# Hyperbolic attention heads computed in [query, key] tiles, with the row minimum as bias of the last Exp

**Profile.** One profiled execution on the slowest core, in us unless ns is written; L12 is line 12 of the kernel. 1 busy time (PEld: TensorE's weight loads), 2 busy tenths in 40 slices (PEclk: granted clock), 3 DMA queues, 4 the chain that ended last, 5 costly groups with the idle time before them and its releaser, 6 DMA issues.

```text
span 262.6 us, 3614 instructions; the slowest of 8 cores (255.2 to 262.6 us)
## 1 busy us (share of the span) xinstructions
PE 178.7 (68%) x1099; PEld 78.9 (30%) x1114; DVE 195.6 (74%) x435; ACT 180.7 (69%) x190; POOL 152.1 (58%) x133
## 2 busy tenths in 40 slices
PE   0186240465796988978868477786856879985873
PEld 0132130132231443222424113222223223742662
DVE  2656863585989678987888989878998985346755
ACT  8513542082379997896898899699767599984241
POOL 9752638806307689657395563936704439876522
PEclk9997855575577799988999955999998899999599
DMA  6215056555510000000000000000000000000002
GB/s 128 59 25 95 17 138 206 178 150 150 135 36 5 0 0 4 0 0 2 1 1 2 0 0 3 0 1 0 2 1 1 3 0 0 2 0 0 1 2 80
DMA packets 6356, 9.39 MB, mean 36 GB/s; under 512 B 886, under 2 KB 5342, under 8 KB 5762
## 3 DMA queue, kind: packets, MB, share of 16 engines
q1 hardware_dynamic: 6338, 9.16, 13.2%
HBM read 6.82 MB, written 2.24 MB: 35 GB/s over the span
## 4 chain that ended last, share of the span: by engine, by line
PE 36%; DVE 30%; ACT 9%; DMA 9%; issue 7%; POOL 4%; SPq 4%; POOLq 0%; another core or an unknown queue 0%; DVEq 0%; ACTq 0%
DVE mx L1047 10%; PE psO L643 8%; PE psS L631 5%; DMA KA<-k_parts 5%; PE psM L690 5%; DVE Rt L974 4%; PE psM L746 3%; PE psM L618 3%; PE psM L671 3%; PE psM L737 2%; ACT Pt L798 2%; DMA x<-x 2%; PE psM L663 2%; PE psM L693 2%; DVE Ut L967 2%
## 5 line engine op out<-in xcount | busy, mean ns | idle before, releaser
L798 ACT ACTIVATE Pt<-psS 128x1024 f32<-128x1024 f32 (+2 forms) x60 | 53.8, 938 | 28.0 <-PE psS L634 21.2
L1047 DVE TENSOR_REDUCE mx<-psM 128x1 f32<-128x512 f32 (+3 forms) x96 | 59.0, 653 | 11.2 <-PE psM L693 6.6
L690 PE MATMUL psM<-KA,QA 128*128 128x512 bf16 (+3 forms) x111 | 37.3, 367 | 21.8 <-DVE mx L1047 12.1
L471 POOL TENSOR_TENSOR Rt<-Rt,mB 128x2048 f32<-128x2048 f32 (+3 forms) x11 | 39.3, 3580 | 16.3 <-ACT Rt L819 9.4
L631 PE MATMUL psS<-QA,KA 128*128 128x512 bf16 (+3 forms) x141 | 38.8, 358 | 2.1 <-ACT Pt L798 1.6
L460 POOL TENSOR_TENSOR Rt<-Rt,early 128x2048 f32<-128x2048 f32 (+1 forms) x5 | 20.4, 4087 | 25.7 <-ACT Rt L807 25.6
L464 POOL TENSOR_SCALAR Rt<-Rt,rcv 128x512 f32<-128x512 f32 (+3 forms) x36 | 23.0, 638 | 16.7 <-ACT Rt L811 14.4
L643 PE MATMUL psO<-Pt,V 128*32 128x512 f32 (+3 forms) x288 | 31.5, 531 | 0.3 <-ACT Pt L798 0.3
L690 PEld LDWEIGHTS psM<-KA,QA 128*128 128x128 bf16 x120 | 12.2, 105 | 49.2 <-DVE mx L1047 29.2
L663 PE MATMUL psM<-QA,KA 128*128 128x512 bf16 (+3 forms) x45 | 15.2, 390 | 15.4 <-DMA KA<-terms 8.7
L803 ACT ACTIVATE Rt<-Rt 128x2048 f32<-128x2048 f32 (+3 forms) x12 | 17.7, 1491 | 8.2 <-DVE Rt L974 8.2
(11 more groups left out here) (147 smaller groups left out, 344.1 us busy)
## 6 DMA issues: line engine op xcount, KB each, us to landing
QA<-q_parts SPq DMA_DIRECT2D x12, 192.0 KB
KA<-k_parts SPq DMA_DIRECT2D x12, 192.0 KB
q_parts<-sp SPq DMA_DIRECT2D x2, 384.0 KB, 5.6
k_parts<-sp SPq DMA_DIRECT2D x2, 384.0 KB, 5.9
x<-x SPq DMA_DIRECT2D x2, 256.0 KB, 4.5
w_sb<-w SPq DMA_DIRECT2D x2, 256.0 KB, 3.3
Rt<-consts SPq DMA_DIRECT2D x1, 384.0 KB, 6.5
out<-x SPq DMA_DIRECT2D x1, 256.0 KB, 2.5
```

Of the source, the lines that this page charges most:

```text
L471: engine.tensor_tensor(tile(k), tile(k), mB[:, :, t0 - HALF * c:t0 - HALF * c + w], ALU.subtract).then_inc(sub_done[place("shift", k)], 1)
L690: last = nc.tensor.matmul(o, queries(s, P * tb, P), KA[:, kh, s, 0:kn], start=True, stop=not diag, skip_group_check=True)
L798: nc.scalar.activation(Pt[:, n % PR, hr[0]:hr[1], 0:w], scores_of(i, hr[1] - hr[0], w), ACT.Exp).then_inc(s_free[i % 2], 1)
L1047: nc.vector.tensor_reduce(mx[:, kh, i0:i0 + ns, tb], misc(u)[:, 0:ns * kn].rearrange("p (s k) -> p s k", s=ns), AX.X, ALU.max).then_inc(fr ...
```

**Old kernel.**

- median of three runs: 261.61 us (260.92 to 264.75)
- profiled execution, its own time: 264.38 us
- span of its slowest core: 262.6 us
- TensorE busy: 178.7 us (68%)
- VectorE busy: 195.6 us (74%)
- ScalarE busy: 180.7 us (69%)
- GpSimd busy: 152.1 us (58%)
- chain that ended last: TensorE 36%, VectorE 30%, ScalarE 9%, DMA 9%

**Reference program.**

```python
def _hyp_attn(q, k, v, curv):
    eps = 1e-06
    tq = jnp.sqrt(1.0 / curv + jnp.sum(q * q, axis=-1, keepdims=True))
    tk = jnp.sqrt(1.0 / curv + jnp.sum(k * k, axis=-1, keepdims=True))
    inner = jnp.einsum('bhtd,bhsd->bhts', q, k) - tq * jnp.swapaxes(tk, -1, -2)
    arg = jnp.maximum(-curv * inner, 1.0 + 1e-07)
    dis = jnp.sqrt(1.0 / curv) * jnp.arccosh(arg)
    scores = 1.0 / (eps + dis) + _causal_bias(q.shape[-2], k.shape[-2], q.dtype)
    return jnp.einsum('bhts,bhsd->bhtd', jax.nn.softmax(scores, axis=-1), v)
```

**Patch.** The hyperbolic scores are computed once, as [query, key]: a step is 128 queries by up to 512 keys for four heads. The clamp that takes the scores out of PSUM also accumulates each row's minimum, which is stored as one more column of the tile (masked keys carry 2^31 from a mask matmul) and so goes through the same functions; negated, it is the bias of the last Exp, which is issued per head. The second set of score products, the maxima's own chain, the shift and the diagonal select go. The probabilities are transposed in blocks of 128 by 128 on TensorE (`pt`), copied out of PSUM by VectorE or ScalarE (with a 0/1 mask on the diagonal) and multiplied with `V` per block. v(v+2) becomes a square, with -1 as bias of the Ln; squares, additions and distances are placed per step on GpSimd, VectorE or ScalarE. The order list is another one throughout.

```diff
+HSTEPS = [(tb, kh) for tb in range(NB) for kh in range(tb // HB + 1)]
+def hspan(k):
+
+    tb, kh = HSTEPS[k]
+    diag = kh == tb // HB
+    w = P * (tb % HB + 1) if diag else HALF
+    return w, w + diag, diag
...
-    kind("max_h", *[u for c in halves for u in MAX_HYP[c]])
-    for name in ("hm_u", "hm_root", "hm_dist", "hm_split", "mth"):
-        kind(name, *halves)
-    kind("mb", *[("mb", c, h) for c in halves for h in range(N_HYP)])
...
-a_stats*2 a_norm*2 fills xT qkv*4 n_power square xT n_root qkv*2 n_scale qkv*2 split*2 part*2 w_abs n_term square
-n_term hterm w_tern n_power n_root load n_scale w_tot split*2 part hterm part hs*5 fill*2 hv hs max_h*5 hs h_ln max1*3
...
+hv a_stats a_norm a_stats fills xT qkv*4 square n_power a_norm n_root n_scale split*2 part*2 n_term w_abs xT hterm
+qkv*4 square n_power n_scale n_root load split*2 hs*3 h_ln h_root load hv*2 fill hterm w_tot fill*2 hs*3 n_term max1*2
...
-    "add_root": [0, 1, 0, 0, 0, 0, 0, 0, 0, 0, 1, 0],
-    "distance": [0, 0, 0, 0, 0, 0, 0, 1, 1, 1, 0, 0],
-    "shift": [0, 0, 0, 0, 0, 1, 0, 0, 0, 0, 0, 0],
+    "square": [2, 1, 2, 1, 2, 1, 0, 2, 0, 0, 0, 0],
+    "add_root": [1, 0, 1, 0, 0, 0, 0, 0, 1, 0, 1, 1],
+    "distance": [0, 1, 0, 2, 1, 0, 2, 0, 0, 2, 0, 0],
+    "pt": [0, 0, 0, 0, 0, 1, 0, 1, 0, 0, 0, 0, 0, 0, 0, 0, 0, 0, 0, 0, 0, 0, 1, 0, 0, 1, 0, 0, 0, 0, 0, 1, 0, 1, 0, 0],
 }
-ON_VECTOR = {what: [bool(v) for v in where] for what, where in CHOICE.items()}
+PLACES = {"square": ("pool", "vector", "scalar"), "add_root": ("pool", "vector"),
+          "distance": ("pool", "vector", "scalar"), "pt": ("vector", "scalar")}
...
+        def square(e, engine, k):
+
+            reached(e, misc_full, tile_read(k - RR))
+            for u in [u for u in UNITS if u[:2] == ("hs", k)][-2:]:
+                evacuated(e, u)
+            e.nop(nofuse=True)
+            engine.tensor_tensor(tile(k), xtile(k), xtile(k), ALU.mult).then_inc(sq_done[place("square", k)], 1)
...
-        def shift(engine, k):
-
-            t0, w, _ = span(k)
-            c = STEPS[k][0]
-            engine.tensor_tensor(tile(k), tile(k), mB[:, :, t0 - HALF * c:t0 - HALF * c + w], ALU.subtract
-                                 ).then_inc(sub_done[place("shift", k)], 1)
...
+                        last = nc.tensor.matmul(o, queries(slot, P * tb, P), KA[:, kh, slot, 0:w],
+                                                start=True, stop=not diag, skip_group_check=True)
+                        if diag:
+                            last = nc.tensor.matmul(o[:, w - P:w], identb, mask_x, start=False, stop=True,
+                                                    skip_group_check=True)
                     last.then_inc(misc_full, 1)
+                elif what == "pt":
+                    tb, s = HBLOCKS[u[1]]
+                    k = HSTEPS.index((tb, s // HB))
+                    c0 = P * (s % HB)
+                    e.wait_ge(hp_ready, k + 1)
+                    transposes(u, [tile(k)[:, h, c0:c0 + P] for h in range(N_HYP)])
...
-                    weighted_sum(Rt[:, k % RR, :, :], HYP_GROUP, k, hpv_done)
+                    j = u[1]
+                    tb, s = HBLOCKS[j]
+                    evacuated(e, ("pt", j))
...
+                if place("square", k) == "scalar":
...
+                    nc.scalar.activation(tile(k), xtile(k), ACT.Square).then_inc(sq_done["scalar"], 1)
+                pass_done(e, sq_done, "square", k)
+                nc.scalar.activation(tile(k), tile(k), ACT.Ln, bias=negone[:, :]).then_inc(h_ln, 1)
...
+                if place("distance", k) == "scalar":
+                    e.wait_ge(h_cosh, k + 1)
+                    e.wait_ge(curv_root, 1)
+                    for h in range(N_HYP):
+                        last = nc.scalar.activation(tile(k)[:, h, :], tile(k)[:, h, :], ACT.Ln, bias=epsb[:, :],
+                                                    scale=rcv[:, h:h + 1])
+                    last.then_inc(h_lnd, 1)
...
+                if diag:
+                    e.wait_ge(score_ready, k + 1)
+                    nc.scalar.activation(nm[:, HSTEPS[k][0], :], tile(k)[:, :, w], ACT.Identity, scale=-1.0
+                                         ).then_inc(nm_ready, 1)
...
-                nc.scalar.activation(tile(k), tile(k), ACT.Exp).then_inc(hp_ready, 1)
+                tb = HSTEPS[k][0]
+                w = hspan(k)[0]
+                e.wait_ge(nm_ready, tb + 1)
+                for h in range(N_HYP):
+                    t = tile(k)[:, h, 0:w]
+                    last = nc.scalar.activation(t, t, ACT.Exp, bias=nm[:, tb, h:h + 1])
+                last.then_inc(hp_ready, 1)
+
+            def block_out(u):
+                computed(e, u)
+                reached(e, hpv_done, u[1] - NPT + 1)
+                nc.scalar.activation(PT[:, u[1] % NPT, :, :].rearrange("p h q -> p (h q)"), misc(u), ACT.Identity
+                                     ).then_inc(freed(u), 1)
...
-                    nc.vector.tensor_scalar(Ut[k % 2][:, h0:h0 + nh, 0:w], misc(u)[:, 0:nh * w].rearrange("p (h t) -> p h t", h=nh),
-                                            -1.0, ARG_MIN, ALU.mult, ALU.max).then_inc(freed(u), 1)
+                    if kh:
+                        evacuated(e, ("hs", k - 1, h0, 1) if nh == 1 else ("hs", k - 1, h0 + nh - 1, 1))
+                    for h in range(h0, h0 + nh):
+                        least = Ut[k % NU][:, h, w:w + 1] if diag else xm[:, tb - HB, h:h + 1]
+                        last = nc.vector.tensor_scalar(Ut[k % NU][:, h, 0:w], misc(u)[:, w * (h - h0):w * (h - h0) + w],
+                                                       ARG_MIN, xm[:, tb - HB, h:h + 1] if kh else None, ALU.max, ALU.min,
+                                                       accum_out=least)
+                    last.then_inc(freed(u), 1)
                 else:
...
-                    u_t = Ut[k % 2][:, :, 0:w]
-                    nc.vector.scalar_tensor_tensor(Rt[:, k % RR, :, 0:w], u_t, 2.0, u_t, ALU.add, ALU.mult).then_inc(v2_ready, 1)
+                    tb, s = HBLOCKS[k]
+                    out = PT[:, k % NPT, :, :]
+                    computed(e, u)
+                    reached(e, hpv_done, k - NPT + 1)
+                    if s == tb:
+                        nc.vector.tensor_tensor(out, misc(u).rearrange("p (h q) -> p h q", h=N_HYP),
+                                                kept.unsqueeze(1).broadcast_to([P, N_HYP, P]), ALU.mult).then_inc(freed(u), 1)
+                    else:
+                        nc.vector.tensor_copy(out.rearrange("p h q -> p (h q)"), misc(u)).then_inc(freed(u), 1)
...
-                nc.gpsimd.affine_select(out=d, in_=d, compare_op=ALU.is_ge, fill=neg, base=0,
-                                        pattern=[[0, N_HYP], [1, P]], channel_multiplier=-1).then_inc(diag_done, 1)
```

More of the change, by code:

```diff
@@ L69, in span, with step_blocks @@
     return t0, HALF * (c + 1) - t0, P * s >= HALF * c
+HSTEPS = [(tb, kh) for tb in range(NB) for kh in range(tb // HB + 1)]
+NH_STEP = len(HSTEPS)
+def hspan(k):
[3 more added lines that the diff above has]
+    return w, w + diag, diag
+HBLOCKS = [(tb, s) for tb in range(NB) for s in range(tb + 1)]
+HB_AT = {b: j for j, b in enumerate(HBLOCKS)}
+def step_blocks(k):
+    tb, kh = HSTEPS[k]
+    return [j for j, (b, s) in enumerate(HBLOCKS) if b == tb and s // HB == kh]
 def step_units(step):
@@ L142, in stages_by_kind @@
     kind("pv", *range(NPOS))
[L144 to L147, removed]
+    kind("hs", *[("hs", k, h, min(HALF // hspan(k)[0], N_HYP)) for k in range(NH_STEP)
+                 for h in range(0, N_HYP, HALF // hspan(k)[0])])
+    for name in ("hv", "h_ln", "h_root", "h_cosh", "h_lnd", "h_inv", "h_exp"):
+        kind(name, *range(NH_STEP))
+    for name in ("pt", "h_pv"):
+        kind(name, *range(len(HBLOCKS)))
     for i in range(len(STD_SETS)):
@@ L225 @@
 KCW = 224
[L226 to L227 removed]
+CMN, CMT, CMX, CM1 = 0, P, 2 * P, 3 * P
+KBW = 4 * P
 def shape_constants():
@@ L236, in shape_constants @@
     b[:, CMT:CMT + P] = np.where(i[:, None] > i[None, :], NEG, 0)
-    for h in range(N_HYP):
-        b[NPART * h:NPART * h + NPART, CSEL + P * h:CSEL + P * h + P] = 1
+    b[:, CMX:CMX + P] = np.where(i[None, :] > i[:, None], FAR, 0)
+    b[:, CM1:CM1 + P] = np.where(i[:, None] > i[None, :], 0, 1)
     inv = (1.0 / np.float32(10000.0) ** (np.arange(0, HD, 2, dtype=np.float32) / np.float32(HD))).astype(np.float32)
@@ L324, in build @@
         mT = sb("mT", [NPART * G, 2, T], BF16)
[L325 to L332, removed]
+        xm = sb("xm", [P, HB, N_HYP])
+        nm = sb("nm", [P, NB, N_HYP])
+        HP = HALF + 2
+        Ut = [early[:, 0:G * HP].rearrange("p (h t) -> p h t", h=G)] + [sb(f"Ut{n}", [P, G, HP]) for n in range(1, NU)]
+        Rt = sb("Rt", [P, RR, G, HP])
+        PT = sb("PT", [P, NPT, G, P])
         Pt = sb("Pt", [P, PR, G, HALF])
@@ L407, in build @@
         msp_ready = [sem(f"msp_ready{i}") for i in range(2)]
[L408 to L420, removed]
```

(42 more changed lines are left out.)

199 lines of the change are left out of this document (69 added, 130 removed).

**Outcome.** New time over old: 1.0234, so slower.

| | before | after |
|---|---|---|
| median | 262.41 us (260.92 to 264.75) | 268.92 us (267.83 to 269.42) |
| ratio, with its 95% interval | | 1.0234 (1.0145 to 1.0323) |
| profiled execution, its own time | 264.38 us | 269.42 us |
| span of the cores, median and slowest | 258.0, 262.6 us | 264.2, 267.6 us |
| chain that ended last | TensorE 36%, VectorE 30%, ScalarE 9%, DMA 9% | TensorE 33%, ScalarE 23%, VectorE 17%, DMA 7% |

What follows compares the result with a forecast made beforehand. The prediction took ScalarE alone to bound the changed kernel: plus 17 us for its work, minus 14 of its waits in the middle, minus 5 at the front, minus some 4 for the maxima barrier, about 255 us, range 243 to 269.

Steps and rivals of the forecast that it cites:

- ScalarE plus 17: Whole kernel: per-head Exp, distance steps, squares, evictions and negated minima add a net 17 us to ScalarE, to about 198 us.
- TensorE nearly even: Whole kernel: TensorE swaps 48 score products for 144 transposes at 0.2 us, 28 us, so its load hardly changes.
- VectorE minus 23: Whole kernel: VectorE loses reductions, v(v+2) passes and copies, gains evictions, squares and additions: net fall some 23 us.
- The per-head Exp: Last hyperbolic Exp: four pieces at 0.628 us instead of one 1.912 us pass, 36 added instructions, 7 us on ScalarE.
- Work taken from one of them alone brings little: Middle of the run: VectorE and ScalarE set the pace together, so relieving one leaves the other as the limit.
- 14 us of its waits in the middle: Middle of the run: a lighter VectorE gives back ScalarE's waits, minus 14 us; 10 us idle named between 110 and 190.
- 5 us at the front: Between 40 and 75 us: finishing the first half's projections first brings earlier loads for the first hyperbolic scores, minus 5 us.
- 4 us for a vanished barrier: Hyperbolic scores: the barrier of the row maxima vanishes, minus some 4 us.
- The rival named beside it: Each block's longer chain (Exp, transpose, eviction, product) leaves ScalarE its waits: 273 us; chance of slower 0.2.

**Why the prediction of 255 us was wrong.**

The kernel went from 262.41 to 268.92 us, ratio 1.0234 (1.0145 to 1.0323); 255 us and a chance of 0.5 for faster by over 2% were on the wrong side; 268.92 lies at the upper end of the range of 243 to 269.

**Main cause, as far as the runs isolate it: the work added to ScalarE, which set the pace until its hyperbolic work was done.** Before, ScalarE and VectorE shared the limit (34.6 and 34.9 us busy of the 40 between 110 and 150 us). The change took 29.1 us from VectorE and gave ScalarE 18.8 us, 180.7 to 199.5. ScalarE then worked between 110 and 190 us for 76.98 of 80 us. The experiment that shows its weight: with the Ln of arccosh cut to one column, 14.8 us less on ScalarE and the order untouched, the changed kernel took 263.67 us, ratio 1.0110 (1.0066 to 1.0153). That gives back about half of the slowdown by the ratios, and 5.4 of 6.2 us by the median span of the cores. That Ln is no added work; with the last Exp, which the change had split by head, issued once for four heads, 6.6 us less on ScalarE, the kernel took 265.91 us and its span was 3.1 us shorter, but the interval of its ratio (1.0023 to 1.0206) overlaps that of the change. An estimate from these two spans: 0.36 to 0.47 us of time for each us of ScalarE's work, so 7 to 9 us for the 18.8. Taking away 108 of the 144 transpositions changed nothing (269.15 us), although TensorE's granted clock fell beside it (0.867 over the span against 0.882) and hid part of that relief.

**The engine loads were nearly right.** ScalarE plus 17 was forecast, plus 18.8 came; TensorE nearly even, plus 2.6 came; VectorE minus 23, minus 29.1 came. The per-head Exp cost what was forecast, 7 us, but by two errors that cancel: a piece of 512 columns lasts 712 ns with its bias and not 628, and pieces in a row overlap (24 of them, 17.1 us added up, keep ScalarE busy for 15.2). With one Exp for four heads ScalarE worked 6.6 us less.

**VectorE's relief is worth time where ScalarE doesn't pay for it.** "Work taken from one of them alone brings little" was a step of the prediction, and it didn't hold: with the hyperbolic maximum reductions of the kernel before shortened to 16 keys, 17.7 us less on VectorE and nothing more on ScalarE, it took 258.81 us, ratio 0.9845 (0.9769 to 0.9921), some 4 us. So the old order held a gain. That ScalarE's price ate it in the changed kernel fits the estimate above, but is argued and not shown, and can't be all: with ScalarE's load near the old one the changed kernel was still 1.1% slower.

**The failed step is the sum: it took waits that ScalarE gives back for time saved, and had no term for the work behind ScalarE's last hyperbolic Exp.** It added ScalarE's 17 us and subtracted 14 us of its waits in the middle, 5 us at the front and 4 us for a vanished barrier. For the middle it had named only 10 us of idle time. The waits did go: ScalarE's idle time between 40 and 75 us fell from 21.1 to 6.3, between 110 and 190 from 10.4 to 3.0, between 190 and 225 from 7.0 to 1.4, more in all than the 23 us of the sum. But on the same engine it rose behind 225 us, from 18.6 to 28.4 us, and by 2 us each in 0 to 40 and 75 to 110. Over the span the waits shrank by 13.8 us, and 18.8 less 13.8 is the 5.0 us by which the slowest core's span grew. ScalarE's hyperbolic work ended at 217.6 us (median of the cores) instead of 235.8, but behind it 46.7 us were still to run, where it was 22.2 before: first some 17.7 us of attention, mostly of the standard groups (the heads that are not hyperbolic), until query blocks 4 and 5 were finished, and then 29.0 us with the rest of blocks 6 and 7 and the closing stages. Those 17.7 us go at TensorE's pace. The slowest core's window from its last hyperbolic Exp to the finish of blocks 4 and 5, kernel after (length, busy time of TensorE, its weight loads, VectorE, ScalarE, GpSimd):

```profile
220.20:238.00 17.80, 17.40 (x186) 8.52 (x177) 5.28 (x13) 11.76 (x15) 0.00 (x0) 1.00 0.01 2
```

TensorE is busy for 17.40 of 17.80 us and ScalarE for 11.76, so a wait that ScalarE is spared in this window is no time saved.

**The front: half right.** The first hyperbolic scores did come some 4 us earlier (on the slowest cores the first clamp at 45.1 instead of 49.0 us; their wait for a load fell from 8.7 to 2.8 us). Not seen: the order that finishes the first half first makes the second half's loads start at 65.4 instead of 50.7 us, and TensorE stands 8.8 us for them, VectorE 8.2 and ScalarE 5.5. With these loads earlier by the order alone the kernel took 266.96 us (265.56 to 268.33) and its cores' span fell by 3.5 us; the intervals overlap, and 8.1 us of wait came back elsewhere, as the row maxima's small transfers then stood behind the loads on the one issuing queue. No run shows the 4 us booked for the barrier by themselves.

**The rival named beside it was not what happened.** A longer chain of each block was to leave ScalarE its waits, for 273 us. Its time was nearer to the measured one than the forecast, but not by its mechanism: in the middle the waits shrank, and the kernel became slower with ScalarE nearly always at work until 225 us.

**The closing stretch**, from the finish of blocks 4 and 5, is 2.1 us longer; from the transposition of the last block's result it is 20.1 us instead of 18.5. In five of eight cores 16 of its matmuls took 3.50 to 3.72 us, in every core of the kernel before 2.02. Two of these, before and after:

```profile
250.82 2.02 PE L746 MATMUL psM<-w_sb,qk 128*128 128x128 f32 x16 [1.08 <-ACT qk L883]
```

```profile
254.19 3.67 PE L764 MATMUL psM<-w_sb,qk 128*128 128x128 f32 x16 [1.08 <-ACT qk L933]
```

Windows of the kernel after ahead of and in that stretch (length, busy time of TensorE, its weight loads, VectorE, ScalarE and GpSimd, then granted clock):

```profile
243.00:246.00 3.00, 1.49 (x12) 1.06 (x10) 2.69 (x13) 0.28 (x1) 0.89 (x2) 1.00 0.00 0
246.00:249.00 3.00, 1.79 (x7) 1.18 (x7) 2.28 (x12) 0.41 (x2) 2.00 (x4) 0.74 0.00 0
249.00:252.00 3.00, 2.64 (x6) 2.19 (x7) 2.42 (x11) 0.76 (x3) 1.82 (x6) 0.50 0.00 0
252.00:255.00 3.00, 1.92 (x7) 1.18 (x6) 0.35 (x1) 1.18 (x3) 0.54 (x1) 0.50 0.01 3
```

And of the kernel before, ending with the window in which most of its 16 matmuls ran:

```profile
240.00:243.00 3.00, 1.22 (x11) 0.58 (x11) 2.62 (x13) 0.79 (x2) 0.71 (x3) 0.94 0.00 0
243.00:246.00 3.00, 2.53 (x8) 1.69 (x8) 1.94 (x10) 0.59 (x2) 1.27 (x4) 0.50 0.01 3
246.00:249.00 3.00, 2.90 (x8) 2.34 (x8) 2.57 (x10) 0.77 (x3) 1.87 (x5) 0.50 0.00 0
249.00:252.00 3.00, 1.92 (x13) 1.40 (x12) 0.78 (x4) 0.97 (x3) 0.83 (x3) 0.93 0.00 0
```

In both kernels TensorE is half idle or more while VectorE normalises (busy 1.49 and 1.22 of 3 us in the first window of each), and the granted clock then falls to 0.50, the 1.2 GHz of its two levels. They differ in when it rises: before, it was back at 0.93 when these 16 matmuls ran; after, on five cores, it was not. That costs those cores some 1.6 us, the difference of the two durations. Why it rose later there was not tested. The Trainium skill, "TensorE: Matmul & The Clock Gate", Part 1, has it that the throttled state is the default and that activity releases it; the windows above agree, with the clock at 0.50 behind the quiet stretch and at 0.93 behind a window in which TensorE was busy for 2.90 of 3 us.

**What stays open.** With the short Ln ScalarE's load is close to the old one (184.7 against 180.7 us), VectorE's is 29.9 us lower, and the kernel is still 1.1% slower than before. The longer close (1.6 us longer there, 28.5 against 26.9) and the second half's late loads may be parts of that; how much the new order costs, the standard groups' attention behind the hyperbolic work above all, was not isolated. The short Ln and the earlier loads were not tried together. Nor is ScalarE's price one number: 6.5 us more ScalarE work in the kernel before, with its Exp and Ln issued per head, cost nothing that can be told from the noise (264.41 us, ratio 1.0026, 0.9974 to 1.0077), so the old order absorbed that much.

**What to carry to other kernels.**

When two engines share the limit, relieving one can pay (some 4 us here), and can stop paying when the other takes the work: price the exchange by the engine that gains, and look for the form that leaves it alone (here a bias that does not break one pass into a piece per head). Waits that an engine gives back in the middle are not time saved until the end is followed too: look at what still has to run behind the engine's last instruction, and at whether its idle time only moves there. An order that brings one half's first work forward should be checked for the loads of the other half, on the queue that issues both.

**What the runs showed of the hardware.**

- A bias held in a tile makes an activation longer: 2001 ns for the Ln with a bias against 1912 ns for the Ln without, both 128 x 2048, and 712 against 629 ns for the Exp on 128 x 512. The Trainium skill, "ScalarE: Activation LUTs", section "What ACT_TABLE_LOAD costs", gives about 93 ns for each such operand; the trace agrees, with 89 and 83 ns. Splitting a pass into four without a bias added 0.09 us of busy time per added piece.
- The clamp that also accumulates the minimum took 687 ns on 512 columns of PSUM, as the clamp without it did (687), and 747 with the other half's minimum as a second operand; a second instruction of 82 to 83 ns, which reads the accumulator, stands behind each of the 48.
- GpSimd's product of a tile with itself (128 x 2048) took 3.61 us, its sum of two different tiles 4.55.
- Less work on TensorE brought no time here, beside a lower granted clock: with 108 transpositions gone, it was 0.57 between 219 and 223 us on the slowest core (0.70 and 1.00 on the others), where it was 1.00 on every core with them, and 0.867 instead of 0.882 over the span.
